# Adds and gate weights on GpSimd, finished rows transposed by VectorE, in a ViT block with four experts

## The diff under test

GpSimd takes over y_added and gates. In gates the comparison and the factor 1/(i+1) are now one tensor_scalar on zb, followed by plain products with ez. h2 and rows get 416 columns (13 blocks of 32). TensorE's to_rows and ScalarE's copy go; VectorE transposes each of the two channel blocks of h2 in 32 by 32 squares into rows, where partition 32a+n, column 32j+c holds channel 32a+c of token 32j+n. SyncE stores that in 12 transfers per pair, in pieces of 32 channels (128 bytes) of a token. VectorE's order moves slightly (early(14) ahead, rows_of_pair in slot 6).

```diff
@@ sizes and tiles
+    NB = -(-N // 32)
+    NROW = NB * 32
-        h2 = sb("h2", [P, 2, DK, NPAD])
+        h2 = sb("h2", [P, 2, DK, NROW])
-        rows = sb("rows", [HB, 2, 2, D])
+        rows = sb("rows", [P, DK, NROW])
@@ sync
-            def store(t, img):
-                sp.wait_ge(rows_ready, at(t, 2, img + 1))
-                for b in range(2):
-                    sp.dma_start(out[token_rows(t, img, b), :], rows[0:rows_of[b], img, b, :]).then_inc(rows_out[img], 16)
+            def store(t):
+                sp.wait_ge(rows_ready, at(t, 1, 1))
+                to = out[t * N:(t + 1) * N, :].rearrange("n (m a c) -> n a m c", m=DK, a=4)
+                full = (NB - 1) * 32
+                for a in range(4):
+                    for m in range(DK):
+                        sp.dma_start(to[0:full, a, m, :].rearrange("(j n) c -> n j c", n=32),
+                                     rows[32 * a:32 * a + 32, m, 0:full].rearrange("p (j c) -> p j c", c=32)).then_inc(rows_out, 16)
+                    sp.dma_start(to[full:N, a], rows[32 * a:32 * a + N - full, :, full:NROW]).then_inc(rows_out, 16)
-                    if s in (9, 12) and has_t:
-                        store(t, s // 12)
+                    if s == 9 and has_t:
+                        store(t)
@@ gpsimd
+            def gates(n):
+                pool.wait_ge(gate, at(n, 8, 2))
+                wait(pool, yw_ready, 2 * n * E)
...
+                nc.gpsimd.tensor_copy(weights(0, E), places(ez[:], 0, E))
+                for i, above in ((1, -LN3), (2, 0.0), (3, LN3)):
+                    pool.wait_ge(gate, at(n, 8, 2 * i))
+                    nc.gpsimd.tensor_scalar(u[:], zb[:], above, 1.0 / (i + 1), ALU.is_gt, ALU.mult).then_inc(gate, 1)
+                    pool.wait_ge(gate, at(n, 8, 2 * i + 1))
+                    for first, place, count in ((i * 2 * GP, 0, E - i), (E - i, E - i, i)):
+                        ins = nc.gpsimd.tensor_tensor(weights(first, count), places(ez[:], place, count), places(u[:], place, count), ALU.mult)
+                    ins.then_inc(gate, 1)
+            def y_added(x, m):
+                pool.wait_ge(yw_ready, at(x, 2, m + 1))
+                part = h2[:, x // E % 2, m, 0:N]
+                nc.gpsimd.tensor_tensor(part, part, yw[:, m, :], ALU.add).then_inc(y_ready, 1)
...
                     if has_n:
                         hidden_sums(n * UNITS // 2 + s)
+                    x = n * E + s // 4 - 1
+                    if s % 4 == 3 and (has_n and x >= 0 or s == 3 and has_t):
+                        y_added(x, 0)
+                    if s % 4 == 0 and (has_n and x >= 1 or s in (0, 4) and has_t):
+                        y_added(x - 1, 1)
+                    if s == 5 and has_n:
+                        gates(n)
@@ scalar
-            def rows_of_pair(t, img):
-                act.wait_ge(rows_done, at(t, 2, img + 1))
-                wait(act, rows_out[img], at(t, 32, 0))
-                nc.scalar.activation(rows[:, img].rearrange("p b d -> p (b d)"), ps[0:HB, 1, :], ACT.Copy).then_inc(rows_ready, 1)
@@ vector
-            def gates(n, ranks):
...
-            def y_added(x, m):
...
+            def rows_of_pair(t):
+                dve.wait_ge(y_ready, at(t, 2 * E, 2 * E))
+                wait(dve, rows_out, at(t, STORES * 16, 0))
+                for m in range(DK):
+                    ins = nc.vector.transpose(rows[:, m, :], h2[:, t % 2, m, :])
+                ins.then_inc(rows_ready, 1)
...
-                    if k == 6 and has_n:
-                        gates(n, (2, 3))
+                    if k == 6 and has_t:
+                        rows_of_pair(t)
...
-                    if k == 5 and has_n:
-                        gates(n, (0, 1))
@@ tensor
-            def to_rows(t, img, *free):
-                pe.wait_ge(y_ready, at(t, 2 * E, 2 * E))
...
-                for half in range(2):
-                    first = img * S + half * HB
-                    for m in range(DK):
-                        ins = transpose(ps[0:HB, 1, half * D + m * P:half * D + (m + 1) * P], h2[:, t % 2, m, first:first + HB], P)
-                ins.then_inc(rows_done, 1)
```

More of the change, by code:

```diff
@@ L122, in vit_block @@
         x_in = sem("x_in")
-        rows_out = [sem(f"rows_out{i}") for i in range(2)]
+        rows_out = sem("rows_out")
         pool_const = sem("pool_const")
@@ L195, in vit_block @@
         y_ready = sem("y_ready")
-        rows_done = sem("rows_done")
         rows_ready = sem("rows_ready")
@@ L201, in at @@
             return pair * per + k
-        def token_rows(pair, img, b):
-            first = pair * 2 * S + img * S + b * HB
-            return slice(first, first + rows_of[b])
         def home(piece, pair):
@@ L285, in vit_block @@
         PREP = 4
+        STORES = 4 * (DK + 1)
         block = ctx.enter_context(nc.Block())
@@ L339, in _ @@
             run_steps(step)
-            for img in range(2):
-                sp.wait_ge(rows_out[img], 32 * PAIRS)
+            sp.wait_ge(rows_out, STORES * 16 * PAIRS)
         @block.gpsimd
@@ L392, in hidden_sums, with places, weights @@
                 nc.gpsimd.tensor_tensor(t4(c), b[:, 0, 1, :], b[:, 1, 0, :], ALU.subtract).then_inc(t_ready, 1)
+            def gates(n):
+                pool.wait_ge(gate, at(n, 8, 2))
+                wait(pool, yw_ready, 2 * n * E)
+                def places(flat, first, count):
+                    return flat.rearrange("p (q r) -> p r q", r=E)[:, first:first + count, :]
+                def weights(first, count):
+                    return w_e[:, first:first + count * (2 * GP + 1)].rearrange("p (r x) -> p r x", x=2 * GP + 1)[:, :, 0:2 * GP:E]
+                nc.gpsimd.tensor_copy(weights(0, E), places(ez[:], 0, E))
[10 more added lines that the diff above has]
+                nc.gpsimd.tensor_tensor(part, part, yw[:, m, :], ALU.add).then_inc(y_ready, 1)
             def step(pair, has_b, has_f, has_n, has_t):
-                b, f, n = pair, pair + 1, pair - 1
+                b, f, n, t = pair, pair + 1, pair - 1, pair - 2
                 for s in range(16):
@@ L545, in step @@
                         h_of(f, k)
-                    if k == 7 and has_t:
-                        rows_of_pair(t, 0)
                     if k in (5, 6) and has_f:
@@ L569, in step @@
                         v_of(f, 1)
-                    if k == 2 and has_t:
-                        rows_of_pair(t, 1)
                     if k != 6:
@@ L684, in h2_of @@
                 dve.wait_ge(out_done, at(b, 2, m + 1))
-                wait(dve, rows_done, at(b - 2, 2, 2))
+                wait(dve, rows_ready, at(b - 2, 1, 1))
                 nc.vector.scalar_tensor_tensor(out=h2[:, b % 2, m, 0:N], in0=bank(f"out{m}", b)[:, 0:N], scalar=bo_c[:, m:m + 1], in1=h[:, b % 2, m, :],
@@ L767, in y_weighted @@
                                                op0=ALU.add, op1=ALU.mult).then_inc(yw_ready, 1)
-            def y_added(x, m):
-                dve.wait_ge(yw_ready, at(x, 2, m + 1))
-                part = h2[:, x // E % 2, m, 0:N]
-                nc.vector.tensor_tensor(part, part, yw[:, m, :], ALU.add).then_inc(y_ready, 1)
+            def rows_of_pair(t):
[4 more added lines that the diff above has]
+                ins.then_inc(rows_ready, 1)
             def step(pair, has_b, has_f, has_n, has_t):
@@ L795, in late @@
                     x = (n * E + s // 4) - 1
-                    if s % 4 == 0 and (has_n and x >= 1 or s in (0, 4) and has_t):
-                        y_added(x - 1, 1)
                     if s % 4 == 3 and (has_n and x >= 0 or s < 4 and has_t):
                         y_weighted(x, 0)
-                        y_added(x, 0)
                 for k in range(8):
@@ L827, in step @@
                         normal(b, (k - 3) // 2)
-                    if k == 5 and has_n:
-                        gates(n, (0, 1))
                 for k in range(8):
-                    if k < 6 and k != 3:
+                    if k < 7 and k != 3:
                         early(8 + k)
@@ L859, in step @@
                         normal_rows2(b)
-                    if k >= 6:
-                        early(8 + k)
+                    if k == 7:
+                        early(15)
                     if k == 7 and has_b:
@@ L1053, in lows_to_columns @@
                 ins.then_inc(lowT_done, 1)
-            def to_rows(t, img, *free):
-                pe.wait_ge(y_ready, at(t, 2 * E, 2 * E))
-                wait(pe, rows_ready, at(t, 2, img))
-                for w in free:
-                    pe.wait_ge(*w)
-                for half in range(2):
-                    first = img * S + half * HB
-                    for m in range(DK):
-                        ins = transpose(ps[0:HB, 1, half * D + m * P:half * D + (m + 1) * P], h2[:, t % 2, m, first:first + HB], P)
-                ins.then_inc(rows_done, 1)
             def first_step():
@@ L1216, in step @@
                     project_v(f, 0, read(15))
-                if has_t:
```

(9 more changed lines are left out.)

## What the kernel has to compute

```python
h = tok(x)                                  # patches @ W + b + pos, class token in front
h = h + attention(layernorm(h))             # 16 heads of 16, "stablemax" instead of softmax
# layernorm, then the mixture of 4 experts (256 -> 1024 -> 256):
u = sigmoid(x @ Wu + bu); k = clip(ceil(u * 4), 1, 4)
y = relu(x @ W1[e] + b1[e]) @ W2[e] + b2[e]           # all four experts
for i in range(1, 5):
    e_idx = (s_idx + i - 1) % 4                       # expert by token number
    out += where(k >= i, u / i, 0) * y[e_idx]
h = h + out
```

## Where the time went without the edit

| | before |
|---|---|
| median of 3 runs | 4254.23 us (4253.67 to 4254.46) |
| profiled execution, time and span | 4255.13 us, span 4253.0 us |
| granted TensorE clock, mean | 0.988 |
| TensorE busy | 4115.4 us (97%) |
| VectorE busy | 2784.8 us (65%) |
| ScalarE busy | 2130.2 us (50%) |
| GpSimd busy | 1424.0 us (33%) |
| main DMA queue | 507424 packets, 292.85 MB, 23.3% of 16 engines' span |
| stretch 2002 to 2133 us | 131.00 us, of which TensorE busy 128.74 |
| issues of rows to out_rows | 128, 98 or 99 KB each |

### Profiler output for the unedited kernel

The page is one execution under the profiler, slowest core; times in us unless marked ns, Lnnn a source line. Parts: engine busy times, 40 slices in busy tenths (PEclk is TensorE's granted clock), DMA queues, the critical chain, the costliest instruction groups (busy, mean ns, idle before and its releaser), DMA issues.

```text
span 4253.0 us, 71626 instructions
## 1 busy us (share of the span) xinstructions
PE 4115.4 (97%) x26944; PEld 2948.4 (69%) x26944; DVE 2784.8 (65%) x4231; ACT 2130.2 (50%) x3009; POOL 1424.0 (33%) x1693
## 2 busy tenths in 40 slices
PE   6799999999999999999999999999999999999999
PEld 3467776777767677767777776777677776767777
DVE  4567666666676676666666766766666666667664
ACT  3444555445554445554455544455544555544552
POOL 3133333333333333333332333333333333333333
PEclk7799999999999999999999999999999999999999
DMA  3122222222222222222222222222222222222222
GB/s 110 31 68 63 72 71 71 73 63 71 66 78 71 70 66 69 71 71 76 61 71 71 73 71 71 67 71 69 73 74 62 70 73 74 71 68 67 62 74 75
DMA packets 510786, 297.52 MB, mean 70 GB/s; under 512 B 27824, under 2 KB 501616, under 8 KB 509936
## 3 DMA queue, kind: packets, MB, share of 16 engines
q1 hardware_dynamic: 507424, 292.85, 23.3%
q10 hardware_dynamic: 3024, 0.09, 0.0%
HBM read 279.93 MB, written 12.91 MB: 69 GB/s over the span
## 4 chain that ended last, share of the span: by engine, by line
PE 75%; DVE 12%; issue 9%; ACT 2%; POOL 2%; DMA 0%; ACTq 0%; DVEq 0%; POOLq 0%; SPq 0%
PE ps L894 26%; PE ps L924 22%; PE ps L951 5%; PE ps L967 4%; PE ps L936 4%; PE ps L1026 3%; PE ps L985 3%; PE ps L1035 3%; DVE w_e L724 2%; PE ps L1043 2%; DVE probs L600 2%; DVE lows L671 2%; PE ps L876 1%; DVE k_one L662 1%; ACT probs L434 1%
## 5 line engine op out<-in xcount | busy, mean ns | idle before, releaser
L894 PE MATMUL ps<-xn,w1s 128*128 128x394 f32 x4096 | 1577.0, 507 | 1.8 <-DVE den L610 1.8
L386 POOL TENSOR_TENSOR hT<-hT 128x394 f32<-128x394 f32 x512 | 599.0, 1170 | 1938.9 <-ACT hT L528 1214.6
L528 ACT ACTIVATE hT<-ps,b1s 128x394 f32<-128x394 f32 x1024 | 603.5, 589 | 1177.4 <-PE ps L894 1172.6
L894 PEld LDWEIGHTS ps<-xn,w1s 128*128 128x128 f32 x4096 | 727.5, 190 | 486.1 <-issue 117.6
L924 PEld LDWEIGHTS ps<-hT,w_s 128*128 128x128 f32 x4096 | 704.8, 189 | 146.6 <-POOL hT L388 2.3
L600 DVE SCALAR_TENSOR_TENSOR probs<-probs,ps 99x788 f32<-99x788 f32 x512 | 483.3, 970 | 473.1 <-ACT probs L434 473.1
L924 PE MATMUL ps<-hT,w_s 128*128 128x197 f32 x4096 | 765.8, 329 | 1.4 <-POOL hT L388 1.4
L671 DVE TENSOR_REDUCE lows<-ps 99x8 f32<-99x1576 f32 (+1 forms) x256 | 460.0, 1798 | 359.7 <-PE ps L951 356.4
L924 PEld LDWEIGHTS ps<-hT,w_a 128*128 128x128 f32 x3072 | 526.8, 189 | 134.0 <-DVE yw L742 34.1
L924 PE MATMUL ps<-hT,w_a 128*128 128x197 f32 x3072 | 577.9, 331 | 14.9 <-DVE yw L742 14.9
L439 ACT ACTIVATE probs<-probs 99x1576 f32<-99x1576 f32 x256 | 388.5, 1518 | 225.1 <-DVE probs L600 225.1
(11 more groups left out here) (96 smaller groups left out, 3817.6 us busy)
## 6 DMA issues: line engine op xcount, KB each, us to landing
w1s<-in_w SPq DMA_DIRECT2D x1024, 128.0 KB, 2.3
w_a<-in_w SPq DMA_DIRECT2D x384, 256.0 KB, 2.9
x<-in_xT SPq DMA_DIRECT2D x31, 1188.0 KB, 5.5
out_rows<-rows SPq DMA_DIRECT2D x64, 99.0 KB
out_rows<-rows SPq DMA_DIRECT2D x64, 98.0 KB
hT<-in_w SPq DMA_DIRECT2D x4, 1024.0 KB, 10.2
x<-in_xT SPq DMA_DIRECT2D x6, 198.0 KB, 4.3
wtok<-in_w_tok SPq DMA_DIRECT2D x6, 128.0 KB, 3.8
```

The lines of the kernel that those rows point to most:

```text
L386: nc.gpsimd.tensor_tensor(t13(c), b[:, :, 1, :], b[:, 0], ALU.subtract).then_inc(t_ready, 1)
L528: nc.scalar.activation(hidden(c)[:, half], two(ps[:, U0 + up_turn(j) % 2, 0:N]), ACT.Relu, bias=b1s[:, e, g + half * COUPLES:g + half * CO ...
L894: ins = mm(ps[:, U0 + up_turn(j) % 2, 0:N], w1s[:, g, kk, half * P:(half + 1) * P], xn2[:, n % 2, kk, :], start=kk == 0, stop=kk == DK - 1)
```

## Expected

The prediction took TensorE, busy 97% of the span, to bound the kernel. 4254 us less 27 (transposes), 35 (keys) and 10 (smaller waits), plus 8 (end), gave 4190 us, range 4155 to 4232; faster 0.87.

## Timing with the edit

The kernel now needs 1.6% less time.

The changed kernel takes 4187.2 us (median of 4 runs, 4186.85 to 4187.9) against 4253.95 us before: a ratio of 0.9843, 95% interval 0.9826 to 0.986, so about 67 us less. The mean granted TensorE clock is 0.988 in both profiled executions, so the clock has no part in the gain.

The account below looks back on a forecast made before the run.

Parts of the forecast that it names:

- Transposes leaving TensorE: On TensorE, eight row transposes per pair go: two batches of 0.44 us over some 31 steady pairs, 27 us saved.
- The wait for the keys: TensorE's wait for keys that VectorE writes behind the gate work, 39.6 us: most expected back, say 35 us.
- Ten microseconds of smaller waits on VectorE: TensorE's smaller waits on VectorE, 11.0 us of them for the polynomial: 10 us expected back.
- The end: After the last batches: batches of 1.19 us and copies go, 12 issues and small packets come, 5 to 10 us net.
- The adds: VectorE sheds 215.0 us of adds; nearly all the time it sheds was counted as already hidden.
- VectorE's new transposes: On VectorE, two transposes per pair of 416 columns, estimated at 0.4 to 0.9 us each.
- GpSimd: GpSimd gains 256 adds, 300 us, and 200 to 300 us of gates, going from 33% to about 46% busy.
- The queue behind the gates: On GpSimd, some 8 us once per pair; at most a few microseconds of new waits counted.
- The way to slower: Gates on GpSimd at twice the estimate delay hidden sums; TensorE waits 3 to 4 us more per pair, near 4290 us.
- The small stores: Stores of 3,152 packets of 128 bytes per pair: 6 us per pair beside the loads, showing only at the end.

## Review

### Why the prediction was right, and where it missed

The main cause of the 67 us: TensorE bounds the kernel, and two things left its path. It lost eight transposes per pair, and it lost a wait of 39.6 us for the keys (k_one, which the next block of attention needs), which VectorE had written behind its gate computation. With adds and gates moved but the rows still transposed on TensorE the kernel took 4212.8 us and the wait for the keys was gone; with the gates alone put back on VectorE, where the two new transposes now stand in the same slot, it took 4262.1 us and that wait was 69.0 us. The forecast of 4190 us (4155 to 4232) named both, and 4187.2 us were measured. By terms:

- Transposes leaving TensorE, forecast 27 us: right. The kernels with and without them, adds and gates on GpSimd in both, end their last expert product 28.1 us apart, 0.45 us for each of the 62 batches ahead of it. The busy time of the transposes, 39.5 us, would have been too much; the 0.44 us that a batch added to the chain was the right price.
- The wait for the keys, forecast 35 us of 39.6: right, and all of it came back.
- Ten microseconds of smaller waits on VectorE, those for the polynomial above all: wrong. All listed waits but that for the keys came to 92.9 us before and 93.1 us after. The wait for the polynomial was 11.0 us and is 11.5 us; another, of the expert products for yw (the weighted expert output), went away (14.9 us), and one of the transposes for the minima of the attention scores (lows) grew by 16.2 us. Putting one VectorE step back in its old place made the two change places again at 4187.6 us: exchanging two steps of VectorE moved the wait and did not remove it.
- The end, forecast 8 us longer (5 to 10): 4 us. The 12 issues took 7.4 us, more than the 4.8 us that were counted, so what went (two batches and two copies, for two transposes of 1.10 us together) offset more than was counted.
- The adds: the forecast counted nearly all of VectorE's relief as hidden, and for them that is shown: with the adds alone back on VectorE the kernel took 4186.2 us.
- VectorE's new transposes, 0.4 to 0.9 us each: 0.587 us. The Trainium skill, "Vector Engine (DVE) Microarchitecture Reference", section 3.8, has its transpose sustain one element per cycle per lane; the duration for 416 columns, per column the same as that of the fastest adds of 394 columns (553 ns; 1.4 ns either way), is in keeping with it, though no run here varies the width. The forecast gave these transposes no price on the path, and here it missed a condition: they stand directly ahead of the keys. With the rows alone changed and the gates still there, the wait for the keys went from 39.6 to 68.6 us and the kernel took 4259.6 us, no faster than before. With the same transposes one place later it took 4229.7 us. Only because the gates left the same slot were they free.
- GpSimd: adds forecast at 300 us, measured 251.1; gates 200 to 300, measured 360.6. The queue behind the gates was forecast at 8 us and is 11.6 us, as the timeline of GpSimd shows in the steady stretch (two of its rows, the first operation of the gates and the hidden sums that follow them):

```profile
2120.20 0.97 POOL L409 COPY w_e<-ez 128x400 f32<-128x400 f32 x1
...
2131.79 0.98 POOL L389 TENSOR_TENSOR hT<-hT 128x394 f32<-128x394 f32 x1
```

  The delay is caught up one slot later, where GpSimd is idle again for 0.89 us. In the last pair, where TensorE has no attention work between the expert portions, it is not, and the chain that ended last runs through it:

```profile
4117.01 1.82 POOL w_e L415 x2
4118.84 0.90 POOL hT L389
...
4121.49 0.90 POOL hT L389
...
4122.48 0.61 POOL hT L391
4123.09 0.04 issue
4123.13 2.99 PE ps L924 x8
```

  That made TensorE wait 4.0 us once, and the granted clock fell behind it. TensorE's work from 4123 to 4129 us ran at half the clock, 1.2 GHz, and from 4129 us on at 2.4 GHz (stretch, its length, busy us and instructions of each engine, then clock, DMA share, GB/s):

```profile
4123.00:4129.00 6.00, 5.87 (x14) 4.59 (x15) 0.73 (x2) 0.21 (x1) 4.41 (x7) 0.50 0.29 50
4129.00:4139.00 10.00, 10.00 (x47) 7.98 (x46) 1.23 (x3) 2.15 (x4) 2.68 (x4) 1.00 0.27 75
```

  Half of these 6 us, 3 us, is an estimate of what the clock cost on top of the wait; the forecast had no such term. The way to slower, gates that hold back the hidden sums in every pair, did not come.
- The small stores, forecast 6 us of all 16 engines per pair: too high. The queue's share went from 23.3% of 4253.0 us to 24.7% of 4186.0 us, 43 us of 16 engines over 32 pairs, 1.3 us per pair. Either way no wait of TensorE for a load appears after the start. The Trainium skill, "DMA: Bandwidth & Descriptors", section "Specifications", says that below 512 bytes the DMA does read-modify-write and misses line rate; beside loads that lie ahead of their use, no cost of that kind shows in this kernel's time, and no run here isolates it.

So the sum came within 3 us of the time with errors that cancelled, and part of that is luck. Ten microseconds of smaller waits were counted and did not come. Against them stand the wait for the keys (4.6 us better than counted), the end (4 us), the transposes (1 us), and a term that the forecast did not have: TensorE's busy time fell by 4.0 us with adds and gates moved and all its products still there. The measured steps close: with adds and gates moved alone the last expert product ends 42.8 us earlier (4242.47 to 4199.65 us), without the row transposes another 28.1 us, and the end takes 4.0 us back, 66.9 us in all. Of the 42.8 us, 39.6 are the wait for the keys and 4.0 the busy time; why the busy time fell no run isolates.

### What to carry to other kernels

Here, work moved off an engine that does not bound the kernel was worth what it had delayed of a result that the bounding engine waits for, and nothing else: 360 us of gates on GpSimd took away a wait of 39.6 us, 251 us of adds bought none. Before giving such an engine new work, look at which result follows it in its queue; two transposes of 0.59 us on VectorE cost as much in one place (29 us more of waits) as TensorE saved by losing its own, and almost nothing one place later. Price work taken from the bounding engine by the step it adds to the chain, not by its busy time. Look at the granted clock behind each long wait: the wait of 4.0 us in the last pair was followed by 6 us at 1.2 GHz.

### What the runs showed of the hardware

- VectorE and GpSimd slow each other. With the adds on GpSimd, VectorE's weighting just ahead of them took 840 ns in place of 675; with the adds on VectorE, GpSimd's last hidden sum of 197 columns took 630 ns in place of 542. The add of 394 columns took VectorE between 553 and 1294 ns in the kernel before (mean 840) and GpSimd between 881 and 1155 ns (mean 981). The Trainium skill, "GPSIMD Engine Reference", section 8, says that VectorE is structurally about twice as fast at elementwise work and that the two share their SBUF interfaces. The shortest durations here give a factor of 1.6; the means, with both engines at work, only 1.17. Of the 214.5 us that the adds had taken on VectorE, its busy time fell by 140 us only.
- On GpSimd a comparison and a multiplication in one tensor_scalar over 400 columns took 1,542 to 1,588 ns, against about 880 ns for the fastest sums of two tensors of 394 columns there, and against 377 ns (median) for VectorE's one multiplication over 400 columns. The same page of the Trainium skill, section 4.1, calls GpSimd roughly line-rate with one input; for this operation the measurement says otherwise. The 96 of them took 148.9 us; at 880 ns each they would have taken 85 us (an estimate), which is 64 of the 61 to 161 us by which the gates were dearer than forecast.
- A DMA issue of 2.5 KB in 20 small pieces held SyncE's queue 0.84 us, one of 48 KB 0.43 to 0.49 us: four remainder transfers took 3.4 of the 7.4 us of issues at the end.
- A wait of TensorE can cost more than its length. The granted clock fell from 2.4 to 1.2 GHz behind one wait of 4.0 us, and in the kernel with the gates alone put back behind 2 of 30 waits for the keys, of 2.3 us each; it stayed at 1.2 GHz for 4 to 6.5 us of work each time. In the profiled execution of the kernel that changed the rows alone, with 30 waits for the keys of the same length, it did not fall behind any of them.
